# A linear-attention and channel-mix layer: the bf16 copies for the layer norms made on VectorE

### What does this kernel compute?

```python
def attn(x):                                   # x: 8 x 4096 x 1024, float32
    q = softmax(x @ Wq, axis=-1)
    k = softmax(x @ Wk, axis=-2)
    v = x @ Wv
    ctx = einsum('bnd,bne->bde', k, v) * 0.125
    return (einsum('bnd,bde->bne', q, ctx) / 1024) @ Wo + bo

def ffn(x):                                    # x_prev: x one token earlier
    xr = mu_r * x + (1 - mu_r) * x_prev
    xk = mu_k * x + (1 - mu_k) * x_prev
    return sigmoid(xr @ W_r.T) * (square(relu(xk @ W_k.T)) @ W_v.T)

x = layernorm(x + attn(x))
x = layernorm(x + ffn(x))
```

### What was edited?

The bf16 copy of each chunk is made by VectorE right after the sum, and no longer by ScalarE. The wait that keeps `u1_bf` from being overwritten before the earlier statistics matmuls have read it moves along with it.

```diff
@@ stage_Wo
             wait("v", S["womm"], 8 * w + o + 1)
+            if o == 0:
+                wait("v", S["s1m"], 2 * w)
             op("v", "scalar_tensor_tensor", ub[:, o * T:(o + 1) * T],
                pb[bk][:, 0:512], bo_sb[:, o:o + 1],
                ub[:, o * T:(o + 1) * T], ALU.add, ALU.add, inc=S["su1"])
             release(bk, S["su1"], S["su1"].n)
+            wait("v", S["su1"], S["su1"].n)
+            op("v", "tensor_copy", u1_bf[:, o * T:(o + 1) * T],
+               ub[:, o * T:(o + 1) * T], inc=S["u1b"])
@@ ln_mms
         if idx >= 2:
             wait("s", S["s2m"], idx - 1)
-            wait("s", S["s1m"], idx - 1)
...
                inc=S["usq_s"])
-            op("s", "activation", u1_bf[:, d_i * T:(d_i + 1) * T],
-               ub[:, d_i * T:(d_i + 1) * T], ACT.Copy, bias=0.0, scale=1.0,
-               inc=S["u1b"])
             wait("t", S["u1b"], 8 * (idx - 1) + d_i + 1)
@@ stage_ow
             wait("v", S["owm"], 8 * w + m + 1)
+            if m == 0:
+                wait("v", S["s1m"], 2 * w + 1)
             if m >= 1:
                 wait("v", S["owe"], 8 * w + m)
...
             op("v", "tensor_tensor", ub[:, m * T:(m + 1) * T], dd[:],
                hbuf[:, base + 1:base + 1 + T], ALU.add, inc=S["owe"])
+            wait("v", S["owe"], S["owe"].n)
+            op("v", "tensor_copy", u1_bf[:, m * T:(m + 1) * T],
+               ub[:, m * T:(m + 1) * T], inc=S["u1b"])
```

### What does the profiler show before the change?

The page is one execution under the profiler, slowest core; times in us unless marked ns, Lnnn a source line. Parts: engine busy times, 40 slices in busy tenths (PEclk is TensorE's granted clock), DMA queues, the critical chain, the costliest instruction groups (busy, mean ns, idle before and its releaser), DMA issues.

```text
span 1323.3 us, 16632 instructions; the slowest of 8 cores (1309.6 to 1323.3 us)
## 1 busy us (share of the span) xinstructions
PE 1104.6 (83%) x5968; PEld 582.8 (44%) x5968; DVE 630.6 (48%) x1080; ACT 359.6 (27%) x612; POOL 112.2 (8%) x177
## 2 busy tenths in 40 slices
PE   0999889999986999969969969987996996995463
PEld 0444578888772444424424424433442442442121
DVE  0233422230400492593585567369259457646816
ACT  0333100000001323523532442442362243243113
POOL 4341000000000001000000100100100010010000
PEclk9999889999997999989989989998998997998877
DMA  9779990000085224551662643544256265144011
GB/s 135 111 105 142 107 102 1 1 1 1 7 228 115 79 82 133 154 191 64 159 206 76 196 147 108 156 158 163 84 153 232 73 160 190 65 141 178 0 64 64
DMA packets 63631, 149.99 MB, mean 113 GB/s; under 512 B 7936, under 2 KB 24320, under 8 KB 63232
## 3 DMA queue, kind: packets, MB, share of 16 engines
q0 software_dynamic: 42000, 115.35, 37.0%
q1 hardware_dynamic: 21552, 33.58, 7.8%
HBM read 163.59 MB, written 27.26 MB: 144 GB/s over the span
## 4 chain that ended last, share of the span: by engine, by line
PE 71%; DVE 9%; issue 7%; DMA 6%; ACT 5%; POOL 1%; DVEq 0%; ACTq 0%; POOLq 0%
PE pb L154 71%; DVE xw L154 4%; DMA x_bf<-xT 3%; DMA xbfw<-xT 2%; ACT L154 1%; ACT st_rstd L154 1%; DMA wslot<-wscr_wq 1%; DVE xk L154 1%; DVE st_var L154 1%; DMA wslot<-wscr_wv 1%; DVE hbuf L154 1%; POOL x_bf L154 1%; ACT qexp L154 1%; DVE st_mr L154 1%; DVE dd L154 1%
## 5 line engine op out<-in xcount | busy, mean ns | idle before, releaser
L154 PE MATMUL pb<-xbfw,wslot 128*128 128x512 bf16 x512 | 129.3, 418 | 76.3 <-ACT qexp L154 60.7
L154 PE MATMUL pb<-xr,wslot 128*128 128x512 bf16 x512 | 125.4, 383 | 36.5 <-DVE xk L154 28.4
L154 PE MATMUL pb<-wk_bf,x_bf 128*128 128x512 bf16 x512 | 113.8, 386 | 32.0 <-DMA x_bf<-xT 32.0
L154 PE MATMUL pb<-ka,wslot 128*128 128x512 bf16 x512 | 113.3, 383 | 20.2 <-DVE ka L154 10.4
L154 DVE CAST v_sb<-pb 128x256 bf16<-128x256 f32 x128 | 54.3, 425 | 156.0 <-PE pb L154 156.0
L154 PE MATMUL pb<-xk,wslot 128*128 128x512 bf16 x512 | 124.1, 383 | 0.0
L154 ACT ACTIVATE usq<-xw 128x512 bf16<-128x512 f32 x128 | 80.4, 628 | 156.7 <-DVE xw L154 156.7
L154 PE MATMUL pb<-v_sb,kexp 128*128 128x256 bf16 x1024 | 114.6, 275 | 9.0 <-issue 4.7
L154 PE MATMUL pb<-wv_bf,x_bf 128*128 128x256 bf16 x1024 | 114.6, 275 | 7.3 <-DVE v_sb L154 5.1
L154 PEld LDWEIGHTS pb<-xbfw,wslot 128*128 128x128 bf16 x512 | 53.5, 105 | 150.8 <-issue 101.5
L154 PE MATMUL pb<-y_bf,wslot 128*128 128x512 bf16 x512 | 111.8, 379 | 1.1 <-DVE y_bf L154 1.1
(11 more groups left out here) (72 smaller groups left out, 1050.1 us busy)
## 6 DMA issues: line engine op xcount, KB each, us to landing
xw<-xT SPq DMA_DIRECT2D x64, 256.0 KB, 5.8
wslot<-wscr_wq POOLq DMA_DIRECT2D x16, 1024.0 KB, 8.6
wslot<-wscr_wo POOLq DMA_DIRECT2D x16, 1024.0 KB, 9.1
wslot<-wscr_wr POOLq DMA_DIRECT2D x16, 1024.0 KB, 7.5
wslot<-wscr_wk POOLq DMA_DIRECT2D x16, 1024.0 KB, 7.5
wslot<-wscr_wv POOLq DMA_DIRECT2D x16, 1024.0 KB, 7.7
outT<-xw SPq DMA_DIRECT2D x64, 256.0 KB, 2.6
x_bf<-xT POOLq DMA_DIRECT2D x64, 128.0 KB, 4.6
```

The lines of the kernel that those rows point to most:

```text
L154: inst = getattr(e, m)(*a, **k)
```

### How fast was the old version?

| | before |
|---|---|
| device time, median of 2 runs | 1325.72 us (1325.49 to 1325.94) |
| device time of the profiled execution | 1324.86 us |
| its span on the slowest core | 1323.3 us |
| TensorE matmul busy | 1104.6 us, 83% |
| VectorE busy | 630.6 us, 48% |
| ScalarE busy | 359.6 us, 27% |
| ScalarE squares `usq<-xw`, x128 | 80.4 us, 628 ns each |
| ScalarE copies `u_bf<-xw`, x128 | 78.4 us, 613 ns each |
| mean granted TensorE clock, that core | 0.943 |

### What was predicted before the run?

The prediction took TensorE to set the pace where the change acts, with VectorE close behind. 1325.7 us plus 12 us lost in ow minus 4 us gained after Wo gave about 1334 us, range 1326 to 1346 us.

### Did it help?

The kernel now needs 1.2% more time.

| | before | after |
|---|---|---|
| device time, median of all runs | 1326.28 us (10 runs) | 1342.82 us (11 runs) |
| ratio to before, 95% interval | | 1.0117 (1.0083 to 1.0151) |
| VectorE busy, core 0 | 630.6 us, 48% | 680.8 us, 51% |
| ScalarE busy, core 0 | 359.6 us, 27% | 294.0 us, 22% |
| span of core 0 in the profiled execution | 1323.3 us | 1322.1 us |

The kernel became slower by 1.17%, about 15.5 us (11 to 20). Without 1354.99 us the other seven have a mean of 1339.6 us against 1326.0 us before, a ratio of 1.010, or 13.6 us more.

A forecast was written before the change was run, and what follows sets the result against it.

The forecast's parts named there:

- The copy takes about 0.43 us: VectorE, ow and Wo stages: one bf16 copy of 512 columns, estimated from a 694 ns cast of 1024 columns.
- A chunk costs VectorE about 1.95 us, and the last product is 1.5 us late in each window, 12 us in all: ow stage: product, sum with wait, and copy exceed TensorE's 1.74 us per chunk; eight windows lose about 12 us.
- Nothing is lost in Wo: Wo stage: evacuation and copy take VectorE about 1.3 us of the 1.74 us per chunk, so no loss.
- The table load after Wo starts 0.5 us earlier, 4 us in all: Chain after Wo: without ScalarE's last copy, 0.61 us, the load follows the square at once; seven windows gain about 4 us.
- Sum, +12 - 4 = +8 us: Whole kernel: 12 us lost in ow less 4 us gained after Wo, from 1325.7 to about 1334 us.
- The strongest way to the other side: ow stage: the copy overlaps its neighbours, the chunk still fits 1.74 us, only the 4 us gain remains, 1322 us.

### Why the prediction had the right direction, and was short of the size

The kernel became slower because in the ow stage the copy takes VectorE past TensorE's pace. Product, sum and copy cost VectorE 1.93 us per chunk where TensorE needs 1.73 us; over seven chunks the last product comes 1.33 us late, TensorE waits for its PSUM bank 2.07 us instead of 1.12, and the stage takes 19.9 us instead of 18.5, or 21.6 us where the granted clock falls behind the wait. With only the copies of the ow stage moved, the kernel was 1.6 to 2.0% slower; with only those of the Wo stage moved, it took 0.9984 of the time. The forecast was 1334 us, 8 us above before; measured were 15.5 us (11 to 20) by the ratio, and 13.6 us by seven of its eight times, without 1354.99 us, which stands apart from the others (1336.4 to 1342.9 us).

- *The copy takes about 0.43 us.* It took 0.437 us.
- *A chunk costs VectorE about 1.95 us, and the last product is 1.5 us late in each window, 12 us in all.* Measured were 1.93 us, 1.33 us and, in the stage, 1.4 us: 11 us in all.
- *Nothing is lost in Wo.* Right: VectorE still waits 0.45 us per chunk for TensorE there.
- *The table load after Wo starts 0.5 us earlier, 4 us in all.* It started 0.52 us earlier, 3.6 us in seven windows. In the kernel's time less of it arrived: the Wo copies moved alone gave 0.0016 of the time, about 2 us (0.1 to 4.0). ScalarE's freed time, 66 us of busy time, brought nothing else that shows.
- *Sum, +12 - 4 = +8 us.* This is what the pace alone does: with TensorE's wait filled by nine matmuls whose result nobody reads, the ratio was 1.0057, or +7.6 us (5.7 to 9.5). The stages give 11.2 - 3.6 = 7.6 us; that the two figures are equal is in part luck, as the 3.6 us didn't arrive in full.
- The term that was missing is TensorE's clock. I priced the longer wait at its own length. In 10 of 28 windows of the first four cores the granted clock fell from its upper level, 2.4 GHz, to the lower one, 1.2 GHz, right behind the wait, for about 3.4 us, and the stage took 21.6 us, 1.7 us more. Filling the wait removed every such fall and 5 to 6 us of time. The Trainium skill, "TensorE: Matmul & The Clock Gate", section "Part 1: The HAM clock gate", says that the clock is gated by how busy the engine has recently been; the traces agree, as no fall was left in 56 windows with the wait filled.
- *The strongest way to the other side, that the copy overlaps its neighbours so well that it fits.* It did not. Without a copy a chunk takes VectorE 1.59 us, so that 0.14 us of TensorE's 1.73 were free, and the copy adds 0.34 us, although the next product starts before it ends. With every second copy left on ScalarE the pace nearly fitted, the stage took 18.9 us and the ratio was 1.0013.

Why the wait was TensorE's at all: the statistics matmuls wrote to the two banks that the last two products still had to be read from. With the statistics in two banks that were free, all copies still on VectorE, the stage took 18.2 us and the kernel 0.9967 (0.9955 to 0.9979) of the time before. So VectorE's lateness reached TensorE through those banks. That the copies then cost nothing is not shown, as the kernel before was not run with the other banks. In its trace the last copy on ScalarE ended 16.9 us after the first ow matmul (954.90 to 971.77); with the other banks the Wo matmuls began 0.7 us after the last copy (962.73 to 963.43), so that the stage could have taken about 17.6 us with the copies on ScalarE, my estimate, against 18.2 us with them on VectorE.

How far the terms add up: on average over the cores of the profiled executions (cores 4 and 5 of the kernel after left out), the part from the first Q matmul to the end took 915.3 us before, 929.4 us after and 924.0 us with the wait filled. Of the 5.4 us between the last two, 16 falls of 1.7 us on six cores make 4.5 us for a mean core.

What stays open: where the other 0.9 us come from, and what decides in which windows the clock falls; neither was tried.

### What carries over to other kernels?

When work moves to an idle engine, compare that engine's time per chunk with the pace of the engine that feeds it, stage by stage: VectorE was 48% busy over the span and had 0.14 us free per chunk in the one stage that mattered, too little for the 0.34 us that the copy adds. Then find the resource by which it can hold up the bottleneck; here that was a PSUM bank, and naming two other banks turned a loss of 1.0 to 1.2% into a gain of 0.3%. Try such a cure on the kernel before as well, or its gain and the cost of the work moved can't be told apart. A wait of TensorE can cost more than its length if the clock falls behind it, so look at the granted clock and at the spacing of the matmuls that follow.

### What was unexpected of the hardware?

A wait of 2.07 us was enough for the granted clock to fall to half behind it, in some windows and not in others of the same core, while the waits of 1.12 to 1.27 us before the change and of 1.51 to 1.87 us, with half of the copies moved, were never followed by a fall in this stage. With only the ow copies moved, waits of 2.07 to 2.26 us were followed by one in 18 of 28 windows, not 10. The length of the wait therefore doesn't tell by itself whether the clock falls.
